# Layer 0's butterflies and first norms rearranged, layer 1's tables made during the first load, and exponents of the shifted scores taken by halves

## The chip, the cores and the metric

The kernel is one program on one core of a Trainium2 chip. The metric is the device time of one execution in microseconds, the median of several. The trace is of one profiled execution of its own. Engines go by these names: TensorE (PE; its weight loads PEld), VectorE (DVE), ScalarE (ACT), GpSimd (POOL) and SyncE (SP), which issues most transfers.

## The reference, cut to what matters

Four transformer layers run over x of 2x1024 tokens with 128 channels. After each attention and each feed-forward the result is added to x and normalised over the channels (no gain, no offset). The parts that the change touches are these:

```python
# layer 0: 16 heads of 8; softmax inside a segment of 64, plus four softmaxes over every 4th
# token of the segments at -2, -1, +1, +2, each weighted by 1/4
out = attn(q, k, v)
for off in (1, 2):
    for sign in (-1, 1):
        out += where(valid, attn(q, kd[:, n], vd[:, n]) * 0.25, 0)
# layer 0's feed-forward: nine butterfly stages of 2x2 mixes up, gelu, nine stages down
h = butterfly(x @ W_exp + b_exp, up_weights, 512)      # stage: na = w00*a + w01*b, nb = w10*a + w11*b
h = butterfly(gelu(h + up_bias), down_weights, 512)
y = h @ W_con + b_con + down_bias
# layer 1: 16 heads of 64, rotary positions, distance bias
q, k = rope(q, cos(pos*freq), sin(pos*freq)), rope(k, ...)
attn = softmax(q @ k.T / 8 - max(p, .01) * log1p(max(a, .01) * abs(i - j)))
# layers 2 (causal, with a bias in the denominator) and 3: 16 heads of 8 over 1024 tokens
attn = exp(sim - max(sim)) / (sum(exp(sim - max(sim))) + ...)
```

## The kernel before

Five functions run one after another (STAGES): l0, l1_attention, l1_ffn, l2 and l3. Each is a chain of blocks; in a block every engine has its own written-out instruction stream, and semaphores order the streams. A block ends for all engines together. The tokens lie in `x_tok` (16 tiles of 128 tokens, in four groups `tg` of four tiles), the transposed tokens in `xT`.

**Layer 0.** `load_x` brings x in, turns it into xT on TensorE and ScalarE, and SP queues the weights behind x: the attention's, then what `Butterflies` needs. The butterflies are linear, so GpSimd multiplies them out into matrices: nine stages of two products and one sum (a "part" is the products or the sum, so 18 parts) turn W_con into the down matrix, then nine turn W_exp into the up matrix; 36 parts are spread evenly over the steps of the attention's loop. The factors (`coef`) lie as the four numbers of each 2x2 mix side by side, so that a product reads every fourth word. The down factors come in one load of 4.6 MB, the up factors in nine, each as a down stage has been used up. A third butterfly of one partition, the bias row, runs on VectorE: 18 parts, two a step, in steps 12 to 20.

`l0_attention` loops over U = 16 units (token group tg, row r of four heads at a time) and two steps of lag. In a step m TensorE computes scores of unit m, VectorE takes the maxima (line 799 the first), subtracts and sums; ScalarE takes exponents; GpSimd multiplies by the inverse sums; TensorE transposes the probabilities and multiplies by the values. Beside that, "jobs" go through one bank, each waiting until the job ahead has been taken: keys K0 and K1 and queries Q (taken by ScalarE), values V0 and V1 (taken by VectorE), outputs Y (added to x by VectorE). The five jobs of group 0 go before the loop, those of group tg+1 in steps 4tg to 4tg+3, Y of group tg in step 4tg+6. After the loop the norm of the four groups runs: a root on ScalarE, `vector_scale` on VectorE, transposes on TensorE, copies on ScalarE.

**Layer 1.** `l1_attention` begins with a block of its own for the tables: two integer ramps from GpSimd, ten VectorE instructions that make distances and angles reduced to +-pi, the absolute value and two sines on ScalarE, and four VectorE instructions that make rope in four planes (cosine and sine, for q scaled by -0.125). The next block loads the first head pair's weights and clears y on GpSimd, then the loop over eight pairs and two batches begins; outputs are summed into y. `add_norm` adds y to x and normalises.

**Layers 2 and 3** share `small_head_attention`. A turn is a pair of heads of one batch, 16 turns in all and two of lag; its 16 steps are the two heads' eight key blocks. TensorE makes scores for finding each token's lowest (line 2359; VectorE reduces, line 2451), GpSimd turns those into rows that go into the operands (line 2285), and a turn later TensorE makes the shifted scores from the widened operands (line 2380), ScalarE takes their exponent (line 2527) and TensorE multiplies by the values of both heads (line 2398), every second step. Every second turn a set of outputs goes through VectorE. Shifted scores of 1024 columns take two of a ring of three banks of 512. Where both banks lie side by side, one exponent covers 1024 columns, otherwise two do; the next shifted scores wait until every bank they write has been freed:

```python
if bank_taken[m]:
    pe.wait_ge(e_full, bank_taken[m])
for half, bank in (x for group in r_banks[m] for x in group):
    mm = pe.matmul(ring[bank]...)
mm.then_inc(r_full, 1)
```

## Time and profile before

| what | value |
|---|---|
| median of 3 runs | 3323.16 us (3321.31 to 3324.97) |
| profiled execution, its own time | 3325.66 us, span 3323.9 us |
| mean granted TensorE clock | 0.899 of full |
| busy: TensorE, VectorE, ScalarE, GpSimd | 81%, 60%, 48%, 39% of the span |
| layer 0: attention, feed-forward | 12 to 266, 266 to 321 us |
| layer 1: tables, attention, norm | 321 to 343, 343 to 1221, 1221 to 1239 us |
| second layer's attention | about 1980 to 2290 us |
| third layer's attention | about 2500 to 2987 us |

A busy share is an average over stages with different limits, so it doesn't tell what an edit to one stage is worth. The trace is read by stretch: which engine is full there, and what ends the idle time of the one that is nearly full.

### The profile page before, as it was taken

The numbers are of one execution on the slowest core, as the hardware profiler recorded it, in microseconds if no ns is written. First come the engines' busy times: TensorE is split into PE (matmuls) and PEld (weight loads), VectorE is DVE, ScalarE is ACT, GpSimd is POOL, SyncE is SP. The second block draws the span as 40 slices with busy tenths as digits, with TensorE's granted clock in tenths as the row PEclk, the third lists the DMA queues.
The fourth block names the chain that finished last, engine by engine and source line by source line (L and its number), as shares of the span: only waits on it lengthen the run. The fifth ranks groups of instructions, "written<-read, shape, count | busy, mean of one in ns | idle before, by whom it ended". The sixth has DMA issues, their size and how long they took to land. (4 is left out here: it accounts for less than half of the span.)

```text
span 3323.9 us, 53233 instructions
## 1 busy us (share of the span) xinstructions
PE 2692.9 (81%) x20324; PEld 1600.9 (48%) x20324; DVE 2006.7 (60%) x3435; ACT 1600.6 (48%) x2895; POOL 1311.2 (39%) x1592
## 2 busy tenths in 40 slices
PE   6755699999999976767666669997777888877998
PEld 4544377777777753555354533333431222215766
DVE  5694476767667667763767356664566666643223
ACT  3432566666666544552355235554023555553333
POOL 4670466666666635440535116663012222210000
PEclk9877799999999987887888779998886999997999
DMA  3000100100001000000000021010003000000000
GB/s 110 33 1 7 31 24 20 26 23 24 23 23 26 17 18 21 1 0 10 26 1 0 23 64 60 31 34 3 0 25 120 22 22 22 22 1 1 1 0 13
DMA packets 39847, 77.17 MB, mean 23 GB/s; under 512 B 8424, under 2 KB 14061, under 8 KB 38606
## 3 DMA queue, kind: packets, MB, share of 16 engines
q1 hardware_dynamic: 39630, 74.23, 7.3%
q8 instruction: 143, 2.34, 0.3%
q14 instruction: 74, 0.61, 0.1%
HBM read 47.26 MB, written 8.39 MB: 17 GB/s over the span
## 5 line engine op out<-in xcount | busy, mean ns | idle before, releaser
L2451 DVE TENSOR_REDUCE l_lowest<-bank 128x1 f32<-128x1024 f32 (+7 forms) x512 | 487.4, 985 | 234.5 <-PE bank L2359 146.9
L2527 ACT ACTIVATE l_probs_T<-bank 128x512 f32<-128x512 f32 (+7 forms) x613 | 432.4, 727 | 365.4 <-PE bank L2380 361.5
L1344 POOL TENSOR_TENSOR l_probs<-l_probs,l_row_inv 128x1024 f32<-128x1024 f32 x256 | 479.7, 1895 | 290.7 <-DVE l_row_inv L1452 290.7
L1464 DVE CUSTOM_DVE_ANT_0 l_probs<-bank,l_neg_bias 128x1024 f32<-128x1024 f32 x256 | 303.3, 1222 | 209.8 <-PE bank L1374 209.8
L2380 PE MATMUL bank<-l_q_rows,l_k_rows 120*128 120x512 bf16 (+3 forms) x896 | 264.4, 367 | 89.0 <-ACT l_probs_T L2527 80.1
L1513 ACT ACTIVATE l_probs<-l_probs,l_neg_max 128x1024 f32<-128x1024 f32 x256 | 292.6, 1146 | 14.1 <-DVE l_neg_max L1464 10.6
L2359 PE MATMUL bank<-l_k_rows,l_q_rows 72*128 72x512 bf16 (+2 forms) x896 | 275.4, 381 | 26.0 <-DMA l_q_rows<-l_parts_q 20.9
L1523 ACT COPY l_probsT<-bank 128x512 f32<-128x512 f32 x256 | 150.5, 588 | 298.3 <-PE bank L1391 298.3
L1391 PEld LDWEIGHTS bank<-ident,l_probs 128*128 128x128 f32 x2048 | 220.0, 141 | 102.1 <-POOL l_probs L1344 88.7
L1374 PE MATMUL bank<-l_k,l_q 64*128 64x512 f32 x1024 | 259.6, 626 | 9.1 <-DVEq L48 4.8
L2398 PE MATMUL bank<-l_probs_T,l_v_pair 128*32 128x512 f32 (+3 forms) x1792 | 252.0, 563 | 8.8 <-POOL l_probs_T L2316 5.4
L1391 PE MATMUL bank<-ident,l_probs 128*128 128x128 f32 x2048 | 255.9, 278 | 0.0
L1407 PE MATMUL bank<-l_probsT,l_v 128*64 128x128 f32 x4096 | 251.6, 276 | 0.0
L1407 PEld LDWEIGHTS bank<-l_probsT,l_v 128*64 128x64 f32 x4096 | 221.0, 137 | 52.1 <-ACT l_probsT L1523 43.2
L2285 POOL TENSOR_TENSOR l_q_rows<-l_low_turned,l_tile_rows 24x256 bf16<-24x256 f32 x256 | 156.7, 612 | 163.9 <-DVE l_low_turned L2457 145.1
L2359 PEld LDWEIGHTS bank<-l_k_rows,l_q_rows 72*128 72x128 bf16 x896 | 72.0, 99 | 267.1 <-DVE l_lowest L2451 145.7
L2380 PEld LDWEIGHTS bank<-l_q_rows,l_k_rows 120*128 120x128 bf16 x896 | 69.6, 99 | 220.2 <-ACT l_probs_T L2527 146.8
L1476 DVE COPY l_probsT<-bank 128x512 f32<-128x512 f32 x256 | 163.7, 681 | 4.1 <-PE bank L1391 3.9
L2974 ACT ACTIVATE f_hid<-bank,f_b 128x512 f32<-128x512 f32 x144 | 97.7, 687 | 138.5 <-PE bank L2933 137.1
L2933 PE MATMUL bank<-xT,f_w 128*128 x288 | 135.9, 617 | 12.6 <-PEq L48 9.0
L2945 PEld LDWEIGHTS bank<-f_w,f_hid 128*128 128x128 f32 x1152 | 134.0, 192 | 16.3 <-issue 16.3
L1374 PEld LDWEIGHTS bank<-l_k,l_q 64*128 64x128 f32 x1024 | 89.7, 189 | 95.7 <-issue 85.5
(322 smaller groups left out, 4635.9 us busy)
## 6 DMA issues: line engine op xcount, KB each, us to landing
l_rot_across<-l_rot SPq DMA_DIRECT2D x256, 64.0 KB, 2.0
l_k_rows<-l_parts_k SPq DMA_DIRECT2D x64, 144.0 KB
l_q_rows<-l_parts_q SPq DMA_DIRECT2D x192, 48.0 KB
f_coef<-in_L_down_weights SPq DMA_DIRECT2D x1, 4608.0 KB, 14.4
f_coef<-in_L_up_weights SPq DMA_DIRECT2D x9, 512.0 KB
f_w<-in_L_w SPq DMA_DIRECT2D x2, 2304.0 KB
l_parts_q<-l_parts SPq DMA_DIRECT2D x4, 768.0 KB, 4.2
l_parts_k<-l_parts SPq DMA_DIRECT2D x12, 256.0 KB, 4.5
```

The costliest lines, as they stand in the source:

```text
L1344: nc.gpsimd.tensor_tensor(p, p, rinv[:, u:u + 1].broadcast_to([P, L]), ALU.mult).then_inc(p_full.sem, 1)
L1374: mm = pe.matmul(slots[j][:, i * 512:(i + 1) * 512], q[rows, b, n * P:(n + 1) * P], kr[rows, b, i * 512:(i + 1) * 512], start=True, stop=True)
L1391: mm = pe.transpose(t_bank[2 * j + half][:, c * P:(c + 1) * P], probs[:, n % RING, j, c0:c0 + P], k.ident[:, :])
L1407: mm = pe.matmul(o_bank[j * L1_D:(j + 1) * L1_D, c0:c0 + P], v[:, bv, t, j * L1_D:(j + 1) * L1_D], probsT[:, n % 2, j, t * P:(t + 1) * P], ...
L1464: nc.vector.tensor_tensor_reduce(probs[:, n % RING, j, :], slots[j][:, :], nbias[:, odd, j, c0:c0 + L], 1.0, HUGE, ALU.add, ALU.min, nmax[ ...
L1476: nc.vector.tensor_copy(probsT[:, x % 2, j, 512:1024], t_bank[2 * j + 1][:, :]).then_inc(t_dve.sem, 1)
L1513: nc.scalar.activation(p, p, ACT.Exp, bias=nmax[:, u:u + 1], scale=-1.0, accum_out=rsum[:, u:u + 1]).then_inc(e_full.sem, 1)
L2359: mm = pe.matmul(slot[:, c0:c1], qs[0:ROWS, i, j, qt * P:(qt + 1) * P], ks[0:ROWS, i, j, c0:c1], start=True, stop=not causal or c1 <= last ...
L2380: mm = pe.matmul(ring[bank][:, c0 - half * 512:512], ks[0:R_ROWS, i, j, kb * P:(kb + 1) * P], qs[0:R_ROWS, i, j, c0:(half + 1) * 512], sta ...
L2398: mm = pe.matmul(acc_bank[32 * g:32 * g + 32, c0 - half * 512:512], vz[:, c, j, kb, :], pT[:, slot_of(p, step_of[j, kb]), c0:(half + 1) * ...
L2451: v_.tensor_reduce(low[:, j, 0, qt:qt + 1], s_slot[place["scores", p, n] % 2][:, 0:seen(qt)], AX.X, ALU.min).then_inc(s_free, 1)
L2527: nc.scalar.activation(pT[:, slot_of(t - 1, n), c0:c1], k.ps_ring[:, b0:b0 + c1 - c0], ACT.Exp, scale=-1.0).then_inc(e_full, 1)
```

## The change

It has six parts.

1. The tables of layer 1 get a class, `L1Tables`, held over both layers (`l0_l1`). Their two small loads are queued right behind x, the ramps and the angles are made in `load_x`'s block, the absolute distances follow the copies of xT on ScalarE, and ScalarE's sines open its stream in the attention's block. The first head pair's weights and the output weights are queued behind the up factors. Rope has two planes; q's -0.125 is applied where q is turned.
2. The factors are laid out on the host in planes, one for each of the four numbers. The up pass goes first on GpSimd (eight parts ahead of the loop, the other 28 spread over 16 steps); its factors come in three loads, the down factors in nine that wait for up stages of both GpSimd's matrix and VectorE's row. VectorE makes the bias row ahead of the loop (six parts) and in steps 0 to 2 (four each).
3. Jobs of layer 0: K0, K1 and Q of group 0 each have a bank of their own ahead of the loop; V0 goes to step 0, V1 to step 1; the five jobs of group 1 go to steps 1, 2 and 3.
4. The norms of groups 0 to 2 go into the last steps: roots at step 15, scaling at step 16, transposes after the last unit's values. Group 3's stays behind the loop.
5. Layer 1 sums its outputs straight into x_tok; y, its clearing and `add_norm` go, and the norm is `norm_tokens`, of the same form as layer 0's.
6. Shifted scores of layers 2 and 3: each half of 512 has a count of its own. TensorE waits for each half on the exponent three halves back; ScalarE takes one exponent for every half.

```diff
-def load_x(k, more_loads):
+def load_x(k, tables, more_loads):
...
+            tables.load(sp)
             more_loads(sp)
...
+            tables.numbers(pool)
+
+        @block.vector
+        def _(dve):
+            tables.angles(dve)
...
+            tables.distances(act)
...
+    def load_up(self, sp, d):
+
+        sp.dma_start(self.up[:, 0, :], d["L0_ffn_W_exp"]).then_inc(self.loaded, 16)
+        sp.dma_start(self.upb[:, 0, :], d["L0_ffn_b_exp"]).then_inc(self.loaded, 16)
+        sp.dma_start(self.down[:, 0, :], d["L0_W_con_T"]).then_inc(self.loaded, 16)
+        for i in range(L0_STAGES // 3):
+            sp.dma_start(self.coef[:, 3 * i:3 * i + 3, :].rearrange("p s c -> p (s c)"),
+                         d["L0_up_weights"][3 * i * 1024:3 * (i + 1) * 1024].partition_broadcast(P)
+                         ).then_inc(self.up_loaded[i], 16)
...
-        for stage in range(L0_STAGES):
-            sp.wait_ge(self.own, 3 * stage + 2)
-            sp.dma_start(self.coef[:, L0_STAGES - 1 - stage, :],
-                         d["L0_up_weights"][stage * 1024:(stage + 1) * 1024].partition_broadcast(P)
-                         ).then_inc(self.loaded[1], 16)
+        for n in range(L0_STAGES):
+            stage = L0_STAGES - 1 - n
+            sp.wait_ge(self.own, 3 * n + 2)
+            sp.wait_ge(self.own_row, 3 * n + 2)
+            sp.dma_start(self.coef[:, n, :], d["L0_down_weights"][stage * 1024:(stage + 1) * 1024].partition_broadcast(P)
+                         ).then_inc(self.down_loaded, 16)
...
-        w = self.coef[0:rows, stage if down else L0_STAGES - 1 - stage, :].rearrange("p (n s o i) -> p o i n s", s=s, o=2, i=2)
+        w = self.coef[0:rows, n, :].rearrange("p (o i n s) -> p o i n s", s=s, o=2, i=2)
...
-            load_x(k, loads)
-            l0_attention(k, w, mats)
+                mats.load_up(sp, k.dram)
+                tables.load_weights(sp)
+
+            load_x(k, tables, loads)
+            l0_attention(k, w, mats, tables)
...
-    jobs_at[-1] = [(kind, 0) for kind in ("K0", "K1", "Q", "V0", "V1")]
+    jobs_at[-1] = [(kind, 0) for kind in ("K0", "K1", "Q")]
+    jobs_at[0], jobs_at[1], jobs_at[2] = [("V0", 0)], [("V1", 0), ("K0", 1)], [("K1", 1), ("Q", 1)]
+    jobs_at[3] = [("V0", 1), ("V1", 1)]
     for tg in range(NG):
-        if tg + 1 < NG:
+        if 1 <= tg < NG - 1:
...
-        job_bank, o_bank, t_bank = k.ps_out[1], k.ps_out[0], k.ps_turned
+        o_bank, t_bank = k.ps_out[0], k.ps_turned
+        bank_of = lambda kind, tg: t_bank[("K1", "Q").index(kind)] if tg == 0 and kind in ("K1", "Q") else k.ps_out[1]
...
-            done, parts = 0, [(pass_, n) for pass_ in range(2) for n in range(mats.PARTS)]
+            parts = [(pass_, n) for pass_ in (1, 0) for n in range(mats.PARTS)]
+            done = 8
+            for pass_, n in parts[:done]:
+                mats.ready(pool, pass_, n)
+                mats.part(g, own, pass_, n)
...
-                for pass_, n in parts[done:(m + 1) * len(parts) // (U + 1)]:
+                upto = 8 + max(0, m) * (len(parts) - 8) // U
+                for pass_, n in parts[done:upto]:
                     mats.ready(pool, pass_, n)
                     mats.part(g, own, pass_, n)
...
+                    if u == U - 1:
+                        for g in range(NG - 1):
+                            norm.tensor(pe, g)
+            norm.tensor(pe, NG - 1)
...
-            row_parts = {m: range(2 * (m - 12), 2 * (m - 11)) for m in range(12, 12 + L0_STAGES)}
+            row_parts = {-1: range(0, 6), 0: range(6, 10), 1: range(10, 14), 2: range(14, 18)}
...
-            for kind, tg in jobs_at[-1]:
-                if not of_act((kind, tg)):
-                    take(kind, tg)
+            for n in row_parts[-1]:
+                mats.ready(dve, 2, n)
+                mats.part(v_, row, 2, n)
...
+                if m == 2:
+                    row.wait()
+                if m == U:
+                    for g in range(NG - 1):
+                        norm.vector_scale(dve, own, g)
+            norm.vector_scale(dve, own, NG - 1)
...
+            tables.sines(act)
...
+                if m == U - 1:
+                    for g in range(NG - 1):
+                        norm.scalar_root(act, g)
+            for g in range(NG - 1):
                 norm.scalar_store(act, g)
+            norm.scalar_root(act, NG - 1)
+            norm.scalar_store(act, NG - 1)
...
+    def load_weights(self, sp):
+
+        sp.dma_start(self.w[:, :], self.d["L1_qkv"][0, :, :]).then_inc(self.w_loaded, 16)
+        sp.dma_start(self.wo[:, :], self.d["L1_out_w"]).then_inc(self.w_loaded, 16)
+
+    def numbers(self, pool):
+
+        g = self.k.nc.gpsimd
+        g.iota(self.posi[:, :], [[1, L]], base=0, channel_multiplier=0).then_inc(self.made, 1)
+        g.iota(self.ints[:, :], [[1, TABLE]], base=P - L, channel_multiplier=-1).then_inc(self.made, 1)
+        pool.wait_ge(self.made, 2)
+
+    def angles(self, dve):
+
+        c, v_ = Count(dve, self.own), self.k.nc.vector
+        ang, turns, freq = self.rope[:, 0, :], self.turns[:, :], self.freq
+        dve.wait_ge(self.made, 1)
+        c.step(v_.tensor_copy(turns, self.posi[:, :]))
+        dve.wait_ge(self.loaded, 32)
+        c.done(v_.tensor_scalar(self.ap[:, :], self.ap[:, :], 0.01, None, ALU.max))
+        c.step(v_.tensor_scalar(ang, turns, freq[:, 0:1], None, ALU.mult))
+        dve.wait_ge(self.made, 2)
+        c.step(v_.tensor_copy(self.dist[:, :], self.ints[:, :]))
+        c.step(v_.tensor_scalar(turns, ang, 1 / TWO_PI, ROUND, ALU.mult, ALU.add))
+        c.step(v_.tensor_scalar(turns, turns, ROUND, None, ALU.subtract))
+        for part in (PI_A, PI_B, PI_C):
+            c.step(v_.scalar_tensor_tensor(ang, turns, -part, ang, ALU.mult, ALU.add))
+        c.step(v_.tensor_scalar(ang, ang, 3.1415925, -3.1415925, ALU.min, ALU.max))
+
+    def distances(self, act):
+
+        act.wait_ge(self.own, 4)
+        self.k.nc.scalar.activation(self.dist[:, :], self.dist[:, :], ACT.Abs).then_inc(self.roots, 1)
+
+    def sines(self, act):
+
+        a, cos, sin, freq = self.k.nc.scalar, self.rope[:, 0, :], self.rope[:, 1, :], self.freq
+        act.wait_ge(self.own, 10)
+        a.activation(sin, cos, ACT.Sin, scale=freq[:, 1:2]).then_inc(self.roots, 1)
+        act.wait_ge(self.roots, 2)
+        a.activation(cos, cos, ACT.Abs).then_inc(self.roots, 1)
+        act.wait_ge(self.roots, 3)
+        a.activation(cos, cos, ACT.Sin, bias=freq[:, 2:3], scale=-1.0).then_inc(self.roots, 1)
...
-                    nc.vector.tensor_tensor(rot[:, x % 2, 1, :], slot[:, 0:512], rope[:, 2 * kind + 1, half], ALU.mult
-                                            ).then_inc(rotated.sem, 1)
-                    nc.vector.tensor_tensor(rot[:, x % 2, 0, :], slot[:, 0:512], rope[:, 2 * kind, half], ALU.mult
-                                            ).then_inc(prod.sem, 1)
+                    for i, done in ((1, rotated), (0, prod)):
+                        if kind == 0:
+                            ins = nc.vector.scalar_tensor_tensor(rot[:, x % 2, i, :], slot[:, 0:512], -0.125,
+                                                                 rope[:, i, half], ALU.mult, ALU.mult)
+                        else:
+                            ins = nc.vector.tensor_tensor(rot[:, x % 2, i, :], slot[:, 0:512], rope[:, i, half], ALU.mult)
+                        ins.then_inc(done.sem, 1)
...
-                        nc.gpsimd.memset(y[:, :], 0.0)
...
-                        pe.wait_ge(w_loaded, 16)
+                        pe.wait_ge(tables.w_loaded, 32)
...
-                                nc.vector.tensor_tensor(y[:, c0:c0 + 512], y[:, c0:c0 + 512], slots[0][:, 0:512],
-                                                        ALU.add).then_inc(y_free.sem, 1)
+                                x_ = k.x_tok[:, c0:c0 + 512]
+                                nc.vector.tensor_tensor(x_, x_, slots[0][:, 0:512], ALU.add).then_inc(y_free.sem, 1)
...
-        add_norm(k, "l1o", y)
+        norm_tokens(k, "l1o")
...
+    r_halves, exps_done, last_of, at = {}, {}, {}, 0
     for t in range(TURNS):
         for n in range(STEPS):
             if r_on(t):
-                m = r_index(t, n)
-                banks = [(half, (at + i) % RING) for i, half in enumerate(h for h in range(2)
-                                                                         if first_query(steps[n][1]) < (h + 1) * 512)]
-                at += len(banks)
-                whole = len(banks) == 1 or banks[1][1] == banks[0][1] + 1
-                r_banks[m] = [banks] if whole else [banks[:1], banks[1:]]
-                bank_taken[m] = max((last_of.get(bank, 0) for _, bank in banks))
-                for group in r_banks[m]:
-                    exps_done[m] = exps_done.get(m, exps_done.get(m - 1, 0)) + 1
-                    for _, bank in group:
-                        last_of[bank] = exps_done[m]
+                m, r_halves[r_index(t, n)] = r_index(t, n), []
+                for half in range(2):
+                    if first_query(steps[n][1]) < (half + 1) * 512:
+                        at += 1
+                        r_halves[m].append((half, at, at % RING, last_of.get(at % RING, 0)))
+                        last_of[at % RING] = at
+                exps_done[m] = at
...
-                    if bank_taken[m]:
-                        pe.wait_ge(e_full, bank_taken[m])
-                    for half, bank in (x for group in r_banks[m] for x in group):
+                    for half, _, bank, taken in r_halves[m]:
+                        if taken:
+                            pe.wait_ge(e_full, taken)
                         c0 = max(first_query(kb), half * 512)
-                        mm = pe.matmul(ring[bank][:, c0 - half * 512:512], ks[0:R_ROWS, i, j, kb * P:(kb + 1) * P],
-                                       qs[0:R_ROWS, i, j, c0:(half + 1) * 512], start=True, stop=True)
-                    mm.then_inc(r_full, 1)
+                        pe.matmul(ring[bank][:, c0 - half * 512:512], ks[0:R_ROWS, i, j, kb * P:(kb + 1) * P],
+                                  qs[0:R_ROWS, i, j, c0:(half + 1) * 512], start=True, stop=True).then_inc(r_full, 1)
...
-                            act.wait_ge(r_full, m + 1)
-                            for group in r_banks[m]:
-                                c0, c1 = max(first_query(kb), group[0][0] * 512), (group[-1][0] + 1) * 512
-                                b0 = group[0][1] * 512 + c0 - group[0][0] * 512
-                                nc.scalar.activation(pT[:, slot_of(t - 1, n), c0:c1], k.ps_ring[:, b0:b0 + c1 - c0],
+                            for half, number, bank, _ in r_halves[m]:
+                                c0, c1 = max(first_query(kb), half * 512), (half + 1) * 512
+                                act.wait_ge(r_full, number)
+                                nc.scalar.activation(pT[:, slot_of(t - 1, n), c0:c1], ring[bank][:, c0 - half * 512:512],
                                                      ACT.Exp, scale=-1.0).then_inc(e_full, 1)
...
-    out["L0_up_weights"] = a["L0_ffn_up_weights"].reshape(-1)
-    out["L0_down_weights"] = a["L0_ffn_down_weights"].reshape(-1)
+    for n in ("up", "down"):
+        out[f"L0_{n}_weights"] = a[f"L0_ffn_{n}_weights"].transpose(0, 2, 3, 1).reshape(-1)
...
+def l0_l1(k):
+    with ExitStack() as ctx:
+        tables = L1Tables(k, ctx)
+        l0(k, tables)
+        l1_attention(k, tables)
...
+STAGES = [l0_l1, l1_ffn, l2, l3]
```

## Rows read from the trace of the kernel before

**Rows 1.** Windows, third layer's attention: busy us, count per engine; PEclk, DMA share, GB/s.
```profile
2530.00:2540.00 10.00, 9.21 (x25) 1.92 (x25) 4.90 (x4) 4.58 (x7) 1.64 (x7) 0.50 0.58 238
2600.00:2957.00 357.00, 301.58 (x1616) 80.08 (x1614) 246.78 (x288) 210.46 (x272) 95.29 (x268) 1.00 0.06 19
2957.00:2986.00 29.00, 20.14 (x125) 3.93 (x128) 1.05 (x2) 17.72 (x22) 4.07 (x12) 1.00 0.00 1
```

**Rows 2.** Waits, third layer's attention: us in total, times, longest us.
```profile
PE bank L2380 <- ACT l_probs_T L2527: 72.8, 130, 1.1
PEld bank L2380 <- POOL l_q_rows L2285: 9.4, 9, 1.2
```

**Rows 3.** Timeline, a two-step cycle: start, us, engine, operation, [idle before <-releaser].
```profile
2702.19 1.08 ACT L2527 ACTIVATE l_probs_T<-bank 128x512 f32<-128x512 f32 x2 [0.70 <-PE bank L2380]
2703.08 0.60 PE L2359 MATMUL bank<-l_k_rows,l_q_rows 72*128 72x512 bf16 x2
2703.52 0.60 PE L2380 MATMUL bank<-l_q_rows,l_k_rows 120*128 120x512 bf16 x2
2704.16 1.02 ACT L2527 ACTIVATE l_probs_T<-bank 128x1024 f32<-128x1024 f32 x1 [0.88 <-PE bank L2380]
2705.24 0.61 PE L2380 MATMUL bank<-l_q_rows,l_k_rows 120*128 120x512 bf16 x2 [0.68 <-ACT l_probs_T L2527]
2705.77 1.07 PE L2398 MATMUL bank<-l_probs_T,l_v_pair 128*32 128x512 f32 x8
```

**Rows 4.** Timeline, VectorE: two of the marks that come twice a turn.
```profile
2561.13 0.20 DVE L2457 STREAM_TRANSPOSE l_low_turned<-l_low_parts 128x32 f32<-128x32 f32 x1
2877.35 0.20 DVE L2457 STREAM_TRANSPOSE l_low_turned<-l_low_parts 128x32 f32<-128x32 f32 x1
```

**Rows 5.** Waits, second layer's attention.
```profile
PEld bank L2380 <- ACT l_probs_T L2527: 15.7, 22, 1.0
```

**Rows 6.** Timeline, the table stage ahead of layer 1's attention.
```profile
325.14 0.18 DVE L1110 TENSOR_SCALAR l_bias_ap<-l_bias_ap 128x32 f32<-128x32 f32 x1 [5.74 <-DMA l_bias_ap<-in_L_bias_ap]
333.04 0.69 DVE L1118 TENSOR_SCALAR l_rot<-l_rot 128x1024 f32<-128x1024 f32 x1
342.77 6.34 PE L1204 MATMUL bank<-xT,l_w 128*128 128x512 f32 x8 [22.65 <-DMA l_w<-in_L_qkv]
```

**Rows 7.** Timeline, VectorE in the norm after layer 1's attention.
```profile
1221.60 0.69 DVE L228 TENSOR_TENSOR residual<-x_tok,l_y 128x512 f32<-128x512 f32 x1 [0.60 <-PEq L1136]
1236.91 0.43 DVE L268 TENSOR_SCALAR x_tok<-x_new 128x512 f32<-128x512 f32 x1
```

**Rows 8.** Timeline, TensorE at the start of layer 0's attention.
```profile
12.43 1.19 PE L703 MATMUL bank<-xT,l_wk 128*128 128x256 f32 x2 [1.09 <-PEq L293]
35.16 1.97 PE L738 MATMUL bank<-l_k_segs,l_q 32*64 32x128 f32 x64
```

**Rows 9.** Timeline, layer 0's first maxima of a step, and its last copy.
```profile
37.26 1.23 DVE L799 TENSOR_REDUCE l_gmax<-bank 128x16 f32<-128x1024 f32 x1 [1.29 <-PE bank L738]
91.21 1.23 DVE L799 TENSOR_REDUCE l_gmax<-bank 128x16 f32<-128x1024 f32 x1 [2.96 <-PE bank L738]
111.86 1.23 DVE L799 TENSOR_REDUCE l_gmax<-bank 128x16 f32<-128x1024 f32 x1 [5.95 <-PE bank L738]
169.70 1.22 DVE L799 TENSOR_REDUCE l_gmax<-bank 128x16 f32<-128x1024 f32 x1
214.65 1.21 DVE L799 TENSOR_REDUCE l_gmax<-bank 128x16 f32<-128x1024 f32 x1
265.19 0.59 ACT L487 COPY xT<-bank 128x512 f32<-128x512 f32 x1 [0.65 <-PE bank L481]
```

**Rows 10.** Timeline, VectorE: bias-row stage beside GpSimd, then alone.
```profile
177.64 3.88 DVE L547 TENSOR_TENSOR f_tmp_row<-f_up_bias_row,f_coef 1x512 f32<-1x512 f32 x2
181.56 2.32 DVE L540 TENSOR_TENSOR f_up_bias_row<-f_tmp_row 1x512 f32<-1x512 f32 x1
250.76 2.02 DVE L547 TENSOR_TENSOR f_tmp_row<-f_up_bias_row,f_coef 1x512 f32<-1x512 f32 x2
```

185 lines of the change are left out of this document (66 added, 119 removed).

## The prediction

> **What bounds the kernel now.** I read the page's busy shares and slices first, then the stretches whose code the diff touches, one engine-by-engine view each. TensorE is busy four fifths of the span, so what matters in a stretch is whether TensorE has gaps, and what ends them.
>
> The largest touched stretch is the third layer's attention. From 2600 to 2957 us TensorE is busy 301.58 of 357, at full clock; VectorE has 246.78 and ScalarE 210.46 [rows 1]. So TensorE has 55 us of gaps there, and no other engine would be full without them. The waits name the gap: shifted-score matmuls (L2380) waiting for the exponent, 72.8 us in 130 waits over the whole attention [rows 2]. The timeline shows the cycle of two steps: scores, shifted scores, scores, shifted scores, values. The second shifted pair cannot begin until one 1024-wide exponent, from 2704.16 for 1.02, has freed both its banks: it starts at 2705.24 after 0.68 idle [rows 3]. A turn of eight cycles takes (2877.35-2561.13)/11 = 28.75 us (the marks come twice a turn; 23 of them in this stretch) [rows 4]. In the second layer the same wait is small: 15.7 us on the weight load [rows 5].
>
> Two other touched stretches leave TensorE idle: the table stage ahead of layer 1, 22.65 us in which TensorE waits for a weight load issued only there [rows 6], and layer 0's attention, where VectorE and GpSimd share the work and TensorE waits for them.
>
> **The change part by part.**
>
> *Shifted scores by halves, layer 3.* From the timeline: scores to shifted scores 2703.52-2703.08 = 0.44 for a pair, shifted scores to values 2705.77-2705.24 = 0.53, values 1.07 [rows 3]. One cycle of TensorE alone is 3x0.44+0.53+1.07 = 2.9 us. Does the halved wait fit in it? Counted from the cycle's first matmul, the first shifted half starts at 0.44. ScalarE begins 0.42 after a matmul's start (2704.16 against the pair's second half at 2703.52+0.22) and a half exponent takes about 0.55 (1.08 for two [rows 3]; I take 0.6 with its signal): the bank is free at 1.5. The half that needs it, the second of the second pair, is due at 0.44x3+0.22 = 1.54. It fits by almost nothing. ScalarE pays 1.08 for 1.02 per wide piece, and has room. So a warm turn has 8x2.9 = 23.2. I add the slip at the tight point, an estimate of 0.06 a cycle from 1.08-1.02, thus 0.5; and 1.4 for what the halves don't touch in a turn: the per-head shift made by GpSimd (9 waits of up to 1.2 us on the weight load [rows 2]; some 0.7 a turn once TensorE comes sooner), and, every second turn, the outputs' set, which goes through VectorE (0.7 on the mean of two turns, an estimate: one pair of 0.44 and some 0.9 of VectorE's work). That is 25.1, so 3.65 less in each of 14 warm turns, -51. The first turn runs at half clock, where TensorE is its own bound (9.21 of 10 [rows 1]): -2. The last turn has no scores: 20.14 busy of 29.00, with 8.9 of gaps [rows 1]; -7. Sum **-60**. Bounds: -30 if the tight point and the GpSimd chain give back half, and -73 if the whole wait of [rows 2] goes.
>
> *Layer 2.* The same edit against 15.7 us of waits [rows 5], part of which lies under running matmuls: **-5**, from -12 to +3 (about forty extra exponents' starts, were they on the path).
>
> *Tables moved ahead.* The stage from 325.14 to 342.77 [rows 6] goes, with its iotas and loads. TensorE's 22.65 us of idle end on the qkv weights, which now lie in memory since layer 0. What is left is a block's start, about 1 us: **-21.5**. Layer 1's loop pays nothing: one scalar_tensor_tensor in place of a tensor_tensor, and a sum into the tokens in place of another buffer. Its cover is that loop's TensorE, which the page's slices show nearly full there; without it 64 such instructions, each at most one more 0.69 [rows 7], would cost 44.
>
> *First norm of layer 1.* Four adds of 0.69 and four copies of 0.43 leave a VectorE chain [rows 7]: 4x1.12 = **-4.5**; with a cover by the other engines, -2.
>
> *Load stage.* Its new end is the angle chain on VectorE: before it ran from 325.14 to 333.04+0.69 = 333.73, 8.6 us [rows 6]. It needs the iotas and a small load behind x; if it starts at about 8 us, it ends near 16.3, and the first projection moves from 12.43 [rows 8] by **+3.9** (0 to +6). The two small loads are ahead of the layer's weights on SP's queue, which is what the projections wait for. The ScalarE sines and their table load precede its first key copy, some 4 us by the spacing in the old stage, and count within the next term.
>
> *First steps of layer 0.* Before, five projections through one bank took 35.16-12.43 = 22.7 us until the first scores, which led the first maximum by 37.26-35.16 = 2.1 [rows 8, 9]. Without the two value projections: 3/5 of it, 13.6, thus 16.3+13.6+2.1 = 32. VectorE now does three bias-row stages first. A stage beside GpSimd takes 3.88+2.32 = 6.2, alone 2.02 for the products and at most 1 for the sum, 3.0 [rows 10]; three contended ones from 17 end at 35.6. I take 34, **-3.3** against 37.26 (with the load stage's 3.9 in it).
>
> *Bias row in steps 0 to 2.* Six stages, 18 to 37 us; between the ends I take 4.65 each, 28, because GpSimd runs its stages without a pause there. About 3 of it falls into waits that VectorE has in these steps anyway: **+25** (+10 to +34).
>
> The Trainium skill, "SBUF — State Buffer", section "Who interferes with whom", says that a VectorE instruction with both inputs in SBUF and a GpSimd one that reads SBUF shut each other out for a whole instruction. The trace agrees as to the direction, 3.88 against 2.02. By that rule alone the six stages would stand at the upper end, 37, and the sum would be 9 us worse; without any contention it would be 10 better.
>
> *Both value projections in step 3.* The second waits for VectorE's taking of the first through the one bank. A step with such a crossing took 111.86-91.21 = 20.65, where six ordinary steps took 91.21-37.26, 9.0 each [rows 9]: **+10** (+2 to +12).
>
> *Bias row gone from the later steps.* The steps from 169.70 to 214.65 took 44.95 for three, 18 above ordinary [rows 9]; some of that is the crossing's: **-16** (-10 to -18).
>
> *The end of layer 0's attention.* From the last maximum at 214.65 to the last copy at 265.19+0.6 it takes 51.1 [rows 9]. One contended row stage before the last sums (6.2) and three stages alone at the end (three of 2.02+0.7, 8.3 by [rows 10]) go; three norms' VectorE work goes ahead, 3.7; three transposes ahead of the last output projection cost 2.6 and some 2.6 of the work still shows: **-13** (-5 to -17).
>
> Layer 0 in sum: -3.3+25+10-16-13 = **+3** (-20 to +15). The planes (contiguous factors in place of every fourth word) I cost at nothing on GpSimd: no row shows a contiguous product there; if they are faster, layer 0 moves to its lower end. One wait is new on SP: each of nine loads of the down factors waits for GpSimd's and VectorE's up stage that frees its place. Behind them on SP stands nothing of this block, and only GpSimd's down parts wait for them, which are spread over the later steps; if those are late, the feed-forward that needs them is, and layer 0 goes to its upper end.
>
> **Sum**: +3-21.5-4.5-5-60 = -88. Against the profiled execution's 3325.66 that is 3238; the median of the runs is 2.5 below the profiled one: **3235**.
>
> **Rivals.**
> *B, the halves give only half in layer 3.* The slack of 0.04 us in a cycle speaks for it, and that VectorE, 246.78 in 357, is next: its maxima of 1.2 us come sixteen to a turn, and scores wait for their banks. Against it: VectorE's 19.9 a turn leave 5 us. -30 in place of -60: about 3265.
> *C, layer 0 uncontended, layer 3 bound by TensorE alone.* Rows at 3.0 a stage and faster planes give layer 0 -20, layer 3 the whole 73, layer 2 -12: 43 less than forecast, 3192.
> *E, the halves do nothing*: the gap only moves from the shifted scores to the next wait, on the maxima or the shift from GpSimd. Then -23 of tables, norm and layer 0 are left: 3300. The 130 waits of [rows 2] on one cause speak against it.
> *D, slower: TensorE's clock falls in layer 3.* At 2530 to 2540 the granted clock is 0.50 of full, the lower level of 1.2 GHz, and 25 matmuls go in 10 us, where 1616 go in 357 later [rows 1]: a cycle of 16 matmuls takes 6.4 us at that level, 3.3 more than the 25.1/8 = 3.1 forecast. From 88/3.3 = 27 of the 120 cycles at the low level the gain is gone; 40 give 3235+40x3.3 = 3367. Against it: the clock is 1.00 throughout 2600 to 2957 with larger gaps than the change would leave.
> The Trainium skill, "TensorE: Matmul & The Clock Gate", section "A second HAM failure mode: psum-queue depth-cycling", tells of a kernel of 512-wide bf16 matmuls whose clock swung between its levels while banks were cycled with small idles; waiting for every half is of that kind. The trace before, which cycles banks with idles of 0.68, does not show it.
>
> **How the numbers follow.** Forecast A (3205 to 3260) 0.56; B 0.20; C 0.11; E 0.08; D 0.05. The range is 3185 to 3290: it takes in A, B and C and leaves out D and most of E. A measurement of this kernel can tell about 0.2%, 6.6 us, from no change. A, B and C are all faster; of E I put 0.02 at no change, since a layer 0 at its upper end and more would eat it. Faster 0.93, same 0.02, slower 0.05.
>
> **What would show it.** Right: the shifted-score matmuls' wait for the exponent nearly gone in layer 3, a turn near 25 us and TensorE busy over 90% there; no idle of 20 us ahead of layer 1; the norm after layer 1's attention 4 to 5 us shorter; the first projection near 16 us, the first maximum near 34, steps 0 to 2 longer and the last steps of layer 0 shorter. Wrong: a turn of 27 or more with TensorE waiting for maxima or for GpSimd's shift; a granted clock under 1.00 in layer 3; row stages beside GpSimd that hold 6.2 us each; a layer 0 that ends much later than 265.19+0.6+3, or that gains tens of microseconds, which the contended prices here exclude.

## The result, and the profile after

The changed kernel takes 3197.41 us in the median (3194.41 to 3199.54) against 3322.23 (3319.6 to 3324.97): a ratio of 0.9624, with a 95% interval of 0.9607 to 0.9640. That is 125 us faster, where 88 were forecast; the time lies in the range of 3185 to 3290, below forecast A's 3205 to 3260. The two profiled executions are 130.4 apart, because the one before is above all of its runs and the one after near the bottom of its own; the sums below are made against 130.4.

By stage, from the start of a stage's first instruction to the next one's, in the two traces:

| stretch | before | after | difference | forecast |
|---|---|---|---|---|
| start to the first maximum of layer 0 | 37.3 | 33.4 | -3.9 | -3.3 |
| steps 0 to 3 (to the maximum of step 4) | 33.6 | 66.8 | +33.2 | +35 |
| steps 4 to 11 | 98.8 | 94.6 | -4.3 | 0 |
| steps 12 to 14 | 45.0 | 29.7 | -15.2 | -16 |
| step 15 to the last copy | 51.1 | 35.2 | -16.0 | -13 |
| to layer 1's first projection | 77.0 | 55.4 | -21.6 | -21.5 |
| layer 1's attention | 878.8 | 876.4 | -2.5 | 0 |
| its norm | 17.1 | 12.4 | -4.7 | -4.5 |
| to layer 2's first scores | 743.2 | 738.4 | -4.8 | 0 |
| layer 2's attention, first scores to last output set | 312.8 | 304.7 | -8.1 | -5 |
| layer 3's attention, likewise | 485.4 | 403.0 | -82.4 | -60 |

All else stays within 0.2. So the large term is where it was forecast, and a third larger; layer 0's attention ends 6 earlier, not 3 later. A single trace of a stretch is good to a few microseconds only: three runs below leave layer 0 as it is here (the one without the halves and the two with one wait paired) and end its attention at 261.90 to 262.68, where this trace has 259.67, so by them its gain is 3 to 4.

**Layer 3.** The window of warm turns after (us, busy time and count by engine, clock, DMA share, GB/s), which answers to [rows 1]:

```profile
2600.00:2828.00 228.00, 219.48 (x1225) 65.27 (x1223) 186.04 (x214) 159.73 (x307) 71.45 (x206) 1.00 0.06 22
```

TensorE is now busy 219.48 of 228, 96%, against 301.58 of 357; VectorE is next with 186.04, 82%. The waits over the whole attention, answering to [rows 2] (us in total, times, longest):

```profile
PEld bank L2417 <- POOL l_q_rows L2322: 15.6, 16, 1.5
...
PE bank L2417 <- ACT l_probs_T L2562: 2.1, 8, 0.3
```

The matmuls' wait for the exponent has gone from 72.8 us to 2.1. GpSimd's rows for the shift take its place, small: 15.6 on the weight load against 9.4, and 8.0 on the matmuls themselves, where the view of before lists none. A cycle in the timeline, answering to [rows 3]:

```profile
2659.82 0.60 PE L2417 MATMUL bank<-l_q_rows,l_k_rows 120*128 120x512 bf16 x2
...
2660.23 2.06 ACT L2562 ACTIVATE l_probs_T<-bank 128x512 f32<-128x512 f32 x4 [0.77 <-PE bank L2417]
...
2660.68 0.59 PE L2417 MATMUL bank<-l_q_rows,l_k_rows 120*128 120x512 bf16 x2
...
2661.21 1.06 PE L2434 MATMUL bank<-l_probs_T,l_v_pair 128*32 128x512 f32 x8
...
2662.21 0.60 PE L2396 MATMUL bank<-l_k_rows,l_q_rows 72*128 72x512 bf16 x2
...
2662.65 0.60 PE L2417 MATMUL bank<-l_q_rows,l_k_rows 120*128 120x512 bf16 x2
```

From one first shifted pair to the next it is 2662.65-2659.82 = 2.83 us. The four exponents run on end, 2.06 for four; the second pair's second half starts when the first of them has just ended, and TensorE runs without a gap. The marks that come twice a turn [rows 4]:

```profile
2501.44 0.20 DVE L2493 STREAM_TRANSPOSE l_low_turned<-l_low_parts 128x32 f32<-128x32 f32 x1
...
2828.25 0.20 DVE L2493 STREAM_TRANSPOSE l_low_turned<-l_low_parts 128x32 f32<-128x32 f32 x1
```

These two are 27 half turns apart: 326.81/13.5 = 24.2 us a turn, against 28.75.

**Layer 0.** First maxima of steps 0, 3, 4, 12 and 15 and the last copy, answering to [rows 9]:

```profile
33.39 1.21 DVE L793 TENSOR_REDUCE l_gmax<-bank 128x16 f32<-128x1024 f32 x1
...
80.37 1.23 DVE L793 TENSOR_REDUCE l_gmax<-bank 128x16 f32<-128x1024 f32 x1
...
100.20 1.23 DVE L793 TENSOR_REDUCE l_gmax<-bank 128x16 f32<-128x1024 f32 x1 [5.54 <-PE bank L730]
...
194.75 1.22 DVE L793 TENSOR_REDUCE l_gmax<-bank 128x16 f32<-128x1024 f32 x1
...
224.49 1.22 DVE L793 TENSOR_REDUCE l_gmax<-bank 128x16 f32<-128x1024 f32 x1
...
259.09 0.58 ACT L463 COPY xT<-bank 128x512 f32<-128x512 f32 x1 [2.57 <-PE bank L457]
```

The steps that now hold the bias row are long: 80.37-33.39 = 47.0 for three. The step from 80.37 to 100.20 is the crossing of both value projections, 19.8. What was paid there is got back at the end.

**Tables and norm.** TensorE goes on to layer 1 at once, where [rows 6] had an idle of 22.65:

```profile
315.09 5.56 PE L1244 MATMUL bank<-xT,l_w 128*128 128x512 f32 x6 [1.02 <-PEq L968]
```

The norm's VectorE chain [rows 7] begins and ends so; no adds, no copies:

```profile
1191.44 0.87 DVE L429 BATCH_NORM_STATS2 l1o_stats<-x_tok 128x6 f32<-128x128 f32 x4 [0.32 <-PEq L1176]
...
1200.93 1.12 DVE L447 TENSOR_SCALAR x_tok<-x_tok,l1o_mean_var,l1o_rstd 128x128 f32<-128x128 f32 x4
```

### The profile page after: what moved, and what is told of

Same layout as the page of the kernel before. It is cut to its first block and busy times, and to the rows that moved or that the text cites. A ratio compares the mean times of both kernels' runs of the same rounds, so it can differ in the third digit from the quotient of the medians.

```text
span 3193.5 us, 53490 instructions
## 1 busy us (share of the span) xinstructions
PE 2660.0 (83%) x20324; PEld 1604.8 (50%) x20324; DVE 2000.0 (63%) x3423; ACT 1606.6 (50%) x3179; POOL 1289.8 (40%) x1591
## 5 line engine op out<-in xcount | busy, mean ns | idle before, releaser
L2562 ACT ACTIVATE l_probs_T<-bank 128x512 f32<-128x512 f32 (+3 forms) x896 | 439.6, 555 | 268.1 <-PE bank L2417 265.0
L2417 PEld LDWEIGHTS bank<-l_q_rows,l_k_rows 120*128 120x128 bf16 x896 | 80.9, 98 | 140.7 <-ACT l_probs_T L2562 53.2
L2980 PEld LDWEIGHTS bank<-f_w,f_hid 128*128 128x128 f32 x1152 | 134.0, 192 | 16.3 <-issue 16.3
L1415 PEld LDWEIGHTS bank<-l_k,l_q 64*128 64x128 f32 x1024 | 89.7, 189 | 94.6 <-issue 85.3
```

Source lines behind the costliest of these rows:

```text
L1415: mm = pe.matmul(slots[j][:, i * 512:(i + 1) * 512], q[rows, b, n * P:(n + 1) * P], kr[rows, b, i * 512:(i + 1) * 512], start=True, stop=True)
L2417: pe.matmul(ring[bank][:, c0 - half * 512:512], ks[0:R_ROWS, i, j, kb * P:(kb + 1) * P], qs[0:R_ROWS, i, j, c0:(half + 1) * 512], start=Tr ...
L2562: nc.scalar.activation(pT[:, slot_of(t - 1, n), c0:c1], ring[bank][:, c0 - half * 512:512], ACT.Exp, scale=-1.0).then_inc(e_full, 1)
L2980: mm = pe.matmul(y[:, i * C:(i + 1) * C], hid[:, m % 2, c, i * P:(i + 1) * P], w2[:, e, c, :], start=(c == 0 and i == 0), stop=last, skip_ ...
```

## The experiments

**Is the sixth part worth 65 or 90?** The halves alone, in the kernel before:

```diff
-                    if bank_taken[m]:
-                        pe.wait_ge(e_full, bank_taken[m])
...
+                        if taken:
+                            pe.wait_ge(e_full, taken)
...
-                            act.wait_ge(r_full, m + 1)
...
+                                act.wait_ge(r_full, number)
```

> The kernel before with the sixth part alone (shifted scores and their exponents by halves). If the third layer's saving is the halves' own (485.4 us of attention before, 403.0 after: 82, and 8 in the second layer), this runs 90 below the kernel before, about 3232. If the forecast's 65 is what the halves give and the rest came from the other parts or from chance, it runs at about 3257.

Measured: 3230.88 against 3319.73, a ratio of 0.9728 (0.9712 to 0.9744): 89 faster. Layer 3's attention takes 402.65 in its trace, as in the changed kernel. So the whole saving there is the halves' own.

**The rest without it.** The changed kernel with those lines taken back:

```diff
-                        if taken:
-                            pe.wait_ge(e_full, taken)
+                    if bank_taken[m]:
+                        pe.wait_ge(e_full, bank_taken[m])
...
-                                act.wait_ge(r_full, number)
...
+                            act.wait_ge(r_full, m + 1)
```

> The changed kernel with the shifted scores and exponents as before. If the parts add up, it keeps what the trace shows ahead of the second layer (27.7 to the first projection of layer 1, 2.5 in its start, 4.7 in its norm, and perhaps 4 between): 35 to 40 below the kernel before, about 3285. If the parts depend on each other, it and the run of the halves alone do not sum to 125.

Measured: 3291.06, 0.9913 (0.9897 to 0.9930): 29 faster, some 6 short of the 35 to 40 expected. 89 and 29 make 118 of 125, and each of the three intervals is some 5 us to either side; so within that the parts add up, and neither needs the other. The run of the halves alone also bounds what chance does in between: from layer 1's first projection to layer 2's first scores, where its code is that of before, it took 1632.96 against 1639.10. Of the 12 us that the changed kernel gains over that stretch, 4.7 are the norm's; the other 7.3 are about the size of this scatter, and no run shows a cause for them.

**Which side of the halving counts?** TensorE waiting for both banks ahead of a pair:

```diff
-                    for half, _, bank, taken in r_halves[m]:
-                        if taken:
-                            pe.wait_ge(e_full, taken)
+                    if r_halves[m][-1][3]:
+                        pe.wait_ge(e_full, max(x[3] for x in r_halves[m]))
+                    for half, _, bank, taken in r_halves[m]:
```

> The changed kernel, but TensorE waits for both banks ahead of the first half of a pair; ScalarE still works by halves. By the cycle's arithmetic the second pair is then held from 1.32 to 1.51, 0.19 a cycle, 8 cycles in 15 turns: 23 slower than the changed kernel, about 3220. If it is the wait by halves on TensorE that makes the whole saving, it gives back over 60 (3260 or more); if only ScalarE's halves count, it stays at 3197.

Then ScalarE waiting for both halves of the scores:

```diff
-                                act.wait_ge(r_full, number)
+                                act.wait_ge(r_full, exps_done[m])
```

> The changed kernel, but ScalarE begins its first half only when both halves of the scores are there. The first exponent then begins 0.22 later and the bank is free at 1.7 in place of 1.5, for a half due at 1.54: 0.16 a cycle, 19 slower than the changed kernel, about 3216. If the tight point of the forecast's arithmetic is not there (slack over 0.2), it stays within 5 us of 3197.

Measured: 3217.61 (0.9692; 0.9675 to 0.9708) and 3224.28 (0.9706; 0.9689 to 0.9723), 20 and 27 slower than the changed kernel. Here and below, the changed kernel's median comes from a session of its own; by the ratios to each session's kernel before, such differences come out up to 3 us otherwise. Two VectorE marks, twelve half turns apart, with TensorE waiting for the pair:

```profile
2557.36 0.20 DVE L2493 STREAM_TRANSPOSE l_low_turned<-l_low_parts 128x32 f32<-128x32 f32 x1
...
2707.97 0.20 DVE L2493 STREAM_TRANSPOSE l_low_turned<-l_low_parts 128x32 f32<-128x32 f32 x1
```

The same two marks with ScalarE waiting for the pair:

```profile
2566.54 0.20 DVE L2493 STREAM_TRANSPOSE l_low_turned<-l_low_parts 128x32 f32<-128x32 f32 x1
...
2717.79 0.20 DVE L2493 STREAM_TRANSPOSE l_low_turned<-l_low_parts 128x32 f32<-128x32 f32 x1
```

A turn is 150.61/6 = 25.1 and 151.25/6 = 25.2, against 24.2: 0.11 and 0.13 a cycle, where 0.19 and 0.16 were worked out. Layer 3 pays 16 and 18, layer 2 1 and 7. So the arithmetic of the cycle holds to within 0.1 us, and the slack is nearly nothing. Either wait by halves alone keeps four fifths of the 82. Both runs also keep one exponent for every half in place of one over two banks; no run has that with both waits paired, so how much of the four fifths it gives by itself is not shown.

**Is part of it the clock's?** The granted clock by stretches of 5 us (the columns of [rows 1]), in the kernel before:

```profile
2535.00:2540.00 5.00, 4.74 (x15) 0.77 (x14) 1.58 (x2) 2.11 (x3) 1.21 (x6) 0.50 0.21 89
2540.00:2545.00 5.00, 4.74 (x15) 0.79 (x13) 2.45 (x2) 2.05 (x2) 0.00 (x0) 0.50 0.05 20
2545.00:2550.00 5.00, 4.74 (x26) 1.35 (x22) 3.10 (x4) 2.33 (x4) 2.25 (x4) 0.92 0.06 21
```

The same in the changed kernel:

```profile
2472.00:2477.00 5.00, 4.62 (x12) 1.47 (x12) 4.52 (x5) 1.41 (x3) 1.61 (x8) 0.50 1.00 283
2477.00:2482.00 5.00, 4.01 (x15) 1.25 (x13) 4.52 (x6) 3.80 (x8) 2.39 (x4) 0.86 1.04 288
2482.00:2487.00 5.00, 4.89 (x25) 1.58 (x26) 3.89 (x4) 3.70 (x8) 1.06 (x6) 1.00 0.94 386
```

Before, the clock rises near 2545, 43 us after the first scores at 2502.45; after, near 2479, 25 us after those at 2454.53. TensorE's timeline ahead of the rise, in the kernel before:

```profile
2534.36 1.03 PE L2380 MATMUL bank<-l_q_rows,l_k_rows 120*128 120x512 bf16 x2 [0.26 <-ACT l_probs_T L2527]
...
2536.51 1.04 PE L2380 MATMUL bank<-l_q_rows,l_k_rows 120*128 120x512 bf16 x2 [0.26 <-ACT l_probs_T L2527]
...
2542.35 1.04 PE L2380 MATMUL bank<-l_q_rows,l_k_rows 120*128 120x512 bf16 x2 [0.26 <-ACT l_probs_T L2527]
```

And in the changed kernel:

```profile
2473.49 1.01 PE L2396 MATMUL bank<-l_k_rows,l_q_rows 72*128 72x512 bf16 x2 [0.19 <-DVE l_lowest L2487]
...
2474.30 1.06 PE L2417 MATMUL bank<-l_q_rows,l_k_rows 120*128 120x512 bf16 x2
...
2477.71 0.95 PE L2417 MATMUL bank<-l_q_rows,l_k_rows 120*128 120x512 bf16 x2
```

Before, idles of 0.26 on the exponent come back every few matmuls at the lower level of 1.2 GHz; after, the matmuls from 2473.49 follow one another until it rises. I then filled most of the 10 us pause ahead of the first scores (3.4 us of it stayed idle), in the kernel before:

```diff
+                else:
+                    pe.wait_ge(v_copied, NG)
+                    for _ in range(7):
+                        pe.matmul(ring[0], k.ident[:, :], k.xT[:, xcol(0):xcol(0) + 512], start=True, stop=True)
```

> The kernel before with seven extra matmuls (ident times xT, their result never read) in TensorE's 10 us pause ahead of the third layer's first scores. Question: is some of the third layer's 82 us the clock's own? Before, the granted clock is 1.00 at 2488 to 2493, falls in the pause, and is 0.50 until about 2545; in the changed kernel it is back 25 us after the first scores and not 43. If the low clock costs the first turns some 10 us, and the pause brought it, filling the pause saves 5 to 10: 3311 to 3317. If the clock falls all the same once VectorE holds up the scores of the first turn, or if the low clock costs nothing there, the time stays at 3320 or rises by up to 6.

Measured: 3321.51 against 3322.22, 0.9997 (0.9987 to 1.0006): no change. Its windows:

```profile
2500.00:2505.00 5.00, 5.00 (x13) 1.87 (x11) 0.16 (x1) 0.00 (x0) 0.00 (x0) 0.90 0.64 220
2505.00:2510.00 5.00, 2.96 (x10) 0.49 (x8) 5.00 (x5) 0.00 (x0) 0.00 (x0) 0.79 0.56 184
2510.00:2515.00 5.00, 4.40 (x10) 0.53 (x8) 4.94 (x5) 0.00 (x0) 0.59 (x3) 0.50 0.20 74
2540.00:2545.00 5.00, 4.32 (x21) 0.99 (x18) 2.36 (x2) 1.94 (x2) 0.40 (x2) 0.80 0.08 32
```

The clock was up when the scores began, at 2504.21 (0.90 at 2500 to 2505), and fell while VectorE held them up: TensorE is busy 2.96 of 5 and VectorE 5.00. So the pause is not what makes the first turns slow. What the earlier rise is worth can be read from two marks of the kernel before:

```profile
2527.46 0.20 DVE L2457 STREAM_TRANSPOSE l_low_turned<-l_low_parts 128x32 f32<-128x32 f32 x1
...
2547.23 0.20 DVE L2457 STREAM_TRANSPOSE l_low_turned<-l_low_parts 128x32 f32<-128x32 f32 x1
```

This half turn took 19.8, where later ones take 14.4, so some 5 of the 82. With the pause filled the clock rose a little earlier (0.80 at 2540 to 2545), and the same half turn, from 2528.73 to 2546.76, took 18.0; the scores began later by about as much, so the time stayed the same. That the unbroken work brings the earlier rise is argued from these rows, not shown by an edit of its own.

**The planes.** The changed kernel with the factors side by side again:

```diff
-        out[f"L0_{n}_weights"] = a[f"L0_ffn_{n}_weights"].transpose(0, 2, 3, 1).reshape(-1)
+        out[f"L0_{n}_weights"] = a[f"L0_ffn_{n}_weights"].reshape(-1)
...
-        w = self.coef[0:rows, n, :].rearrange("p (o i n s) -> p o i n s", s=s, o=2, i=2)
+        w = self.coef[0:rows, n, :].rearrange("p (n s o i) -> p o i n s", s=s, o=2, i=2)
```

> The changed kernel with the butterfly factors side by side again (every fourth word) in place of planes. GpSimd's pair of products went from 3.04 to 2.50 us and VectorE's row work from 45.8 to 40.1 in sum. If VectorE is the bound in the first steps, this is 5 to 6 slower, about 3203; if GpSimd's products set the end of layer 0, up to 10 slower; if the forecast's zero holds, within 3 of 3197.

Measured: 3213.52, 0.9674 (0.9658 to 0.9690): 16 slower, more than any of the three. Layer 1 begins at 332.64, not 315.09. Layer 0's attention ends 16.9 later in the trace: 4.4 of it come up to the first maximum, 6.6 in steps 0 to 3, 4.2 behind the last maximum. And the planes alone in the kernel before:

```diff
-        w = self.coef[0:rows, stage if down else L0_STAGES - 1 - stage, :].rearrange("p (n s o i) -> p o i n s", s=s, o=2, i=2)
+        w = self.coef[0:rows, stage if down else L0_STAGES - 1 - stage, :].rearrange("p (o i n s) -> p o i n s", s=s, o=2, i=2)
```

> The kernel before with the planes alone: factors laid out by the host in planes, the order of everything else as before. GpSimd's pair of products should go from 3.04 to 2.5 and a row pair alone on VectorE from 2.02 to 1.28, as in the changed kernel. If VectorE's nine stages in steps 12 to 20 lie on the path there as in the first steps of the changed kernel, where planes were worth 16, this gains 8 to 16: 3305 to 3313. If the planes pay only where both engines make stages side by side from the start, it gains under 5: 3316 or more.

Measured: 3315.84 against 3321.11, 0.9982 (0.9972 to 0.9991): 5 faster, at the border between the two theories (in the traces layer 0's attention ends 7.9 earlier). The planes are worth two to three times as much in the changed kernel. That this is because both engines make stages side by side from the start is argued, not shown by a run of its own.

**GpSimd quiet in the first steps.**

```diff
-            done = 8
+            done = 0
...
-                upto = 8 + max(0, m) * (len(parts) - 8) // U
+                upto = min(len(parts), max(0, m - 2) * len(parts) // (U - 3))
```

> The changed kernel with no butterfly parts on GpSimd until step 3 of layer 0; all 36 are spread over the 13 steps behind. If the row stages on VectorE are slow only because of GpSimd beside them (5.0 a stage against 2.0 alone), the first maximum comes at 29 in place of 33.4 and steps 0 to 2 lose 13: about 15 faster, 3182. If GpSimd then sets the pace of the later steps (5.3 of parts and 3.9 of products in a step of 9 to 10), that is given back or more: 3197 to 3207.

Measured: 3191.30, 0.9612 (0.9596 to 0.9628): 6 faster by the medians, intervals overlapping; in the traces layer 1 begins at 309.55 against 315.09. A bias-row stage in VectorE's timeline, in the changed kernel beside GpSimd:

```profile
23.35 3.36 DVE L529 TENSOR_TENSOR f_tmp_row<-f_up_bias_row,f_coef 1x512 f32<-1x512 f32 x2
26.74 1.64 DVE L522 TENSOR_TENSOR f_up_bias_row<-f_tmp_row 1x512 f32<-1x512 f32 x1
```

With GpSimd quiet, in this run:

```profile
25.43 1.28 DVE L529 TENSOR_TENSOR f_tmp_row<-f_up_bias_row,f_coef 1x512 f32<-1x512 f32 x2
26.74 0.68 DVE L522 TENSOR_TENSOR f_up_bias_row<-f_tmp_row 1x512 f32<-1x512 f32 x1
```

With strided factors beside GpSimd, in the run above:

```profile
24.21 5.20 DVE L529 TENSOR_TENSOR f_tmp_row<-f_up_bias_row,f_coef 1x512 f32<-1x512 f32 x2
29.45 1.65 DVE L522 TENSOR_TENSOR f_up_bias_row<-f_tmp_row 1x512 f32<-1x512 f32 x1
```

One stage takes 3.36+1.64 = 5.0, alone 1.28+0.68 = 2.0, strided beside GpSimd 5.20+1.65 = 6.9. The first maximum moves to 28.87 as worked out, and VectorE's row work in sum from 40.1 to 26.4; but steps 0 to 2 lose only 6.8 of the 13 that were worked out. At step 4 the run is 10.9 ahead, at step 15 only 6.6: the parts moved to later steps take back the difference, which is the second theory, in part.

**The crossings.** The timeline of the step of 19.8 from 118.13 in the changed kernel:

```profile
118.09 3.81 PE L712 MATMUL bank<-l_wo,l_oT 128*128 128x128 f32 x32
...
126.08 0.68 DVE L779 TENSOR_TENSOR x_tok<-x_tok,bank 128x512 f32<-128x512 f32 x1
...
126.81 0.69 PE L701 MATMUL bank<-l_wv,xT 128*64 128x128 f32 x2 [4.91 <-DVE x_tok L779]
...
131.73 0.69 DVE L782 TENSOR_TENSOR l_v_segs<-bank,l_bv 128x512 f32<-128x512 f32 x1 [3.44 <-PE bank L704]
...
137.96 1.23 DVE L793 TENSOR_REDUCE l_gmax<-bank 128x16 f32<-128x1024 f32 x1 [5.54 <-PE bank L730]
```

An output projection and a value projection stand in one step and share one bank. The value projection waits until VectorE, at the end of its own step, has added the first to x (126.08); TensorE stands 4.91, the next step's scores stand behind it, and VectorE then waits 5.54 for those. A new order, in which no job stands in the same step behind one that VectorE takes:

```diff
-    jobs_at[0], jobs_at[1], jobs_at[2] = [("V0", 0)], [("V1", 0), ("K0", 1)], [("K1", 1), ("Q", 1)]
-    jobs_at[3] = [("V0", 1), ("V1", 1)]
+    jobs_at[0], jobs_at[1], jobs_at[2], jobs_at[3] = [("V0", 0)], [("V1", 0)], [("K0", 1), ("K1", 1)], [("Q", 1), ("V0", 1)]
     for tg in range(NG):
+        if tg >= 1:
+            jobs_at[R * tg] += [("V1", tg)]
         if 1 <= tg < NG - 1:
-            jobs_at[R * tg] += [("K0", tg + 1), ("K1", tg + 1)]
-            jobs_at[R * tg + 1] += [("Q", tg + 1)]
-            jobs_at[R * tg + 2] += [("V0", tg + 1)]
-            jobs_at[R * tg + 3] += [("V1", tg + 1)]
-        jobs_at[R * tg + R + LAG].insert(0, ("Y", tg))
+            jobs_at[R * tg + 1] += [("K0", tg + 1), ("K1", tg + 1)]
+            jobs_at[R * tg + 2] += [("Q", tg + 1)]
+            jobs_at[R * tg + 3] += [("V0", tg + 1)]
+    for tg in range(NG):
+        jobs_at[R * tg + R + LAG].append(("Y", tg))
```

> The changed kernel with layer 0's jobs in another order: no job that VectorE takes stands ahead of another job in the same step. The steps with such a crossing (3, 6 and 10) last 19.5 to 19.8 in place of some 9. If TensorE stands behind the bank in them, all three shrink and the kernel gains 20 to 28, about 3173. If VectorE's own work fills those steps, only its idle 5.5 ahead of the maxima can go, at most 16; if another wait takes the place, nothing.

Measured: 3178.34, 0.9575 (0.9559 to 0.9591): 19 faster than the changed kernel. VectorE's maxima of the same step in its timeline:

```profile
108.77 1.23 DVE L794 TENSOR_REDUCE l_gmax<-bank 128x16 f32<-128x1024 f32 x1 [1.33 <-PE bank L731]
...
121.80 1.23 DVE L794 TENSOR_REDUCE l_gmax<-bank 128x16 f32<-128x1024 f32 x1 [2.88 <-PE bank L731]
```

13.0 in place of 19.8; the crossing of step 3 falls from 19.8 to 8.6, that of step 10 to 15.3. The crossings were TensorE's wait for the bank, as the first theory has it, a little short of its 20: some of steps 6 and 10 stays, and no run shows what holds it.

**Norms behind the loop again.** The three places where groups 0 to 2 went into the last steps, taken back (VectorE's shown):

```diff
-                if m == U:
-                    for g in range(NG - 1):
-                        norm.vector_scale(dve, own, g)
-            norm.vector_scale(dve, own, NG - 1)
+            for g in range(NG):
+                norm.vector_scale(dve, own, g)
```

> The changed kernel with all four norms of layer 0's attention behind the loop again. By the forecast's prices the early norms are worth 1 to 4 us (3.7 of VectorE less 2.6 of transposes): 3198 to 3201. If the waits in the tail hide the whole of three norms and their transposes and copies, 6 to 10 slower; if scaling beside GpSimd (5.6 us for four where 1.1 is the price alone) holds up the tail, this is faster.

Measured: 3199.13, 0.9636 (0.9619 to 0.9652): not to be told from the changed kernel. In the traces layer 1 begins 3.4 later than in the changed kernel's, but the three runs that leave layer 0 alone begin it 2.5 to 3.2 later too. This part is worth little, as worked out.

**Both that gained.** The new order and the quiet GpSimd together, by the two diffs above:

> The changed kernel with both edits that gained alone: the new order of layer 0's jobs and no butterfly parts on GpSimd until step 3. If they act in different places (crossings in steps 3, 6 and 10; row stages up to step 2), their gains add: 3197 less 19 less 6, about 3172. If GpSimd, with 36 parts in 13 steps that are now shorter, sets the pace, the second edit gives nothing or costs: 3178 to 3190.

Measured: 3170.96 (3166.03 to 3173.34), 0.9542 (0.9529 to 0.9555): 26 below the changed kernel, so the gains add, and this version beats both.

## Why the prediction came out as it did

**Right in place and kind.** The wait that was named in [rows 2] went, and TensorE became the bound of a warm turn. The tables (-21.6 for -21.5), the norm (-4.7 for -4.5), the load stage (first projection at 16.66, 16.3 forecast), the first maximum (33.39 for 34), steps 0 to 3 (+33.2 for +35) and steps 12 to 14 (-15.2 for -16) came out by their rows. Two of these owe something to luck: with the factors strided, as the forecast had them, the first maximum stands at 37.77 and steps 0 to 3 grow by 39.8 (the run without planes). Row stages priced too low and planes priced at nothing cancelled there.

**Too small by 22: layer 3.** The term of -60 measured -82.4. Three parts of it were mis-sized. A warm turn was put at 25.1 and is 24.2: the cycle is 2.83, not 2.9, and the 0.06 of slip at the tight point is not paid at all. Over 13.5 turns that is -61.4. From the first scores to the fourth mark it is 58.7 against 46.9, -11.8 where the first turn was given -2: I took TensorE at half clock as its own bound there, but the clock rose 18 us sooner, which is some 5 of it; the rest is not split further. The last turn gave 9.2 for 7. The upper bound of 73, the whole wait of [rows 2], was no bound: the time that the lower clock costs is not in that wait.

**Layer 0: +3 forecast, -6.1 measured.** The failed step is the planes, costed at nothing. Without them the changed kernel's layer 0 ended 17 later, some 11 beyond the old one, so the other terms together were too kind by 8. The term was priced from an engine by itself. What counted was that both engines' products are shorter, VectorE's pair 1.28 in place of 2.02 and GpSimd's 2.5 in place of 3.0, and that each stands in the way of the other's, in steps where VectorE sets the pace. The -4.3 in steps 4 to 11 is not theirs: without the planes these steps take 95.9, and 95.5 to 95.9 in the three runs that have them and leave layer 0 alone. So about 3 us stay there, against 98.8 before, whose cause is open.

**The rivals.** B, half the gain in layer 3, is out: the slack that it names is as small as forecast, as the two runs with one wait paired show, but it holds. E is out, since the next wait, on GpSimd's rows, is small. C, 43 beyond the forecast, comes nearest: 37 came. Its half on layer 3, TensorE alone as the bound, came true (82 for its 73); its half on layer 0 did not (6 for its 20, and a row stage beside GpSimd still takes 5.0, not 3.0). The time is in the range only because the range took C in. D is out: the granted clock is 1.00 from 2600 to 2828. The Trainium skill's "A second HAM failure mode: psum-queue depth-cycling" (page "TensorE: Matmul & The Clock Gate") tells of a clock that swings under small idles between banks; with waits for every half it does not swing in these warm turns.

## What to carry to other kernels

Where one instruction holds two banks of a ring, count the cycle with each bank released by itself: here a finer release was worth 4.5 us in a turn of 28.75, though it takes 512 exponents for 341 over layer 3's attention. Price a faster instruction by what its neighbour on another engine waits, not only by its own engine's slack. In a queue written by hand, look for two users of one bank in one step when the first is taken by an engine that comes to it at its step's end.
